# A decoder layer on one core: another order of work at the turn of the round, at the start and in the last half round

## Chip, core and metric

The program runs on one core of a Trainium2 chip. The metric is the device time of one execution in microseconds (us). The engines have these names in the rows: PE is TensorE (matrix products; PEld are its weight loads), DVE is VectorE, ACT is ScalarE, POOL is GpSimd, SP is SyncE, which issues most transfers.

## What is computed

A decoder layer over 16 batches of 256 tokens and 512 features, in float32: differential self-attention, attention over a context, and a mixture of experts.

```python
x = x + attn(layernorm(x), ...)        # 16 heads, 4 key/value heads, head size 32
#   lam  = exp(sum(lambda_q1 * lambda_k1)) - exp(sum(lambda_q2 * lambda_k2)) + LAMBDA_INIT
#   out  = (softmax(q1 k1) - lam * softmax(q2 k2)) @ v
#   mean, var over (heads, 2 * head size); out = (out - mean) * rsqrt(var + EPS)
#   then gn_w, gn_b, and the product with Wo
x = x + xattn(layernorm(x), ctx, ...)  # q, k, v from 256 x 256 weights, softmax, product with v
x = x + ffn(layernorm(x), ...)         # router, top 8 of 64 experts, SiLU gated products, 64 places each
```

## The kernel before

The program has two blocks: `attention`, which makes everything up to the routing, and `experts`. All waits and the order of the work are written out by hand. Each engine runs the same `body(r, rd)` for rounds -1 to 17. A round works on up to four batches at once: stage 1 (layer norm, queries, keys and values) of batch r + 1, stage 2 (self-attention in eight units of two heads) of batch r, stage 3 (output product, context attention) of batch r - 1 and stage 4 (routing) of batch r - 2. Rounds 2 to 14 have all four and run in a loop; the rounds around them have fewer (round 16 has stages 3 and 4 alone, round 17 stage 4). On VectorE, ScalarE and GpSimd a round is split into halves "a" and "b".

TensorE's work of a round is `unit(0)` to `unit(8)`: scores of a unit, then `weigh` (weights times values) of the unit two before, with `late(s)` turning the differences, and the other stages' products in between. Small square products ("turned" tiles: `dT`, `qT`, `pT`, `rT`, `xnT`, `keyT`) go through PSUM banks 4 and 5, sums (`kx`, `vx`, `route`, `wo`, `h`, `pv`, `gmean`, `gvar` and others) through banks 6 and 7. `turn_names` gives both orders; banks alternate, `begin` waits until the bank is free and counts `full` up when the product is done, and the reader counts `free` up. So the order of names decides which reader a product waits for: `wo0` takes the bank which `route0` had, `kx1` the bank which `gvar` had.

Around the turn of a round: `turn_queries(n)` turns two of the eight query blocks of the next batch; `scores([(0, 0)])` is the first half of the next unit 0; `mixed(n)` is the context attention's product `h0` or `h1`, which VectorE adds to `x1` and measures for the next layer norm. `gmv` holds the group statistics which VectorE makes of all eight units; TensorE's product `gmean` with the constant `heads` gives the mean, VectorE makes `gdev` (line 871), TensorE's product `gvar` at the start of the next round gives the variance, GpSimd raises it to the power -0.5 (`grs`) and VectorE scales and shifts `oT` with it (line 788, `gdone`); `output(t)` is the product of `oT` with `wo`.

At the start SP loads constants, the first `x`, the weights and the context, and stores rows of zeros from `pr` into spare rows of `out` (`spare_done`). ScalarE's first activation makes `lam`, which VectorE needs for `neglam`.

## Time and profile before

| | |
|---|---|
| median of three runs | 2006.82 us (1995.06 to 2008.66) |
| the profiled execution | 1996.16 us, span 1994.4 us |
| TensorE busy | 1781.8 us, 89% of the span |
| VectorE busy | 1316.0 us, 66% |
| ScalarE busy | 838.7 us, 42% |
| GpSimd busy | 710.4 us, 36% |
| mean granted clock of TensorE | 0.948 |

The span runs from the first to the last instruction. The experts' block fills the last 294 us of it, from about 1700. "Granted clock" is the share of TensorE's full speed which the chip gave: 1.00 is 2.4 GHz and 0.50 is 1.2 GHz. A busy time of an engine says nothing of what it waits for; for that the rows of a timeline give the idle time before an instruction and who ended it.

### The profile page before, as it was taken

What the parts mean: (1) busy time and instruction counts of PE and PEld (TensorE: products, weight loads), DVE (VectorE), ACT (ScalarE), POOL (GpSimd) and SP (SyncE); (2) the same over time, 40 slices, a digit from 0 to 9 for tenths busy, and PEclk for the clock granted to TensorE, in tenths of its full rate; (3) what the DMA queues carried; (4) which work ended last, traced back from release to release, by engine and by line L of the source; (5) the groups of instructions that cost most, each with busy time, mean ns of one, the idle gap of its engine ahead of it and who ended that gap; (6) DMA issues with size and microseconds to landing.
All of it is one profiled execution on the core that took longest, in us unless ns stands there. A gap on an engine that the chain in (4) does not pass through costs nothing. (4 is left out here: it accounts for less than half of the span.)

```text
span 1994.4 us, 29705 instructions
## 1 busy us (share of the span) xinstructions
PE 1781.8 (89%) x8866; PEld 923.1 (46%) x8866; DVE 1316.0 (66%) x3710; ACT 838.7 (42%) x2962; POOL 710.4 (36%) x903
## 2 busy tenths in 40 slices
PE   3789999999999999999999999999999785787886
PEld 1345555554545455555554555555555443222221
DVE  1566777777777777777777878787877655534333
ACT  0354545454545454545454545454545511122221
POOL 1344434343434344343434343433333310222332
PEclk9889999999999999999999999999999897888888
DMA  4000101010101010101010101010004052699883
GB/s 170 22 1 11 43 13 43 12 42 12 42 12 42 12 42 12 42 12 42 12 42 12 42 12 42 12 42 12 32 12 185 2 195 109 227 325 342 300 258 55
DMA packets 36163, 144.40 MB, mean 72 GB/s; under 512 B 3024, under 2 KB 3280, under 8 KB 31824
## 3 DMA queue, kind: packets, MB, share of 16 engines
q1 hardware_dynamic: 28944, 125.96, 16.8%
q0 software_dynamic: 7168, 17.83, 4.1%
q8 instruction: 24, 0.39, 0.1%
q14 instruction: 27, 0.22, 0.0%
HBM read 117.29 MB, written 26.48 MB: 72 GB/s over the span
## 5 line engine op out<-in xcount | busy, mean ns | idle before, releaser
L398 POOL TENSOR_SCALAR ex<-ex,rden 128x128 f32<-128x128 f32 (+1 forms) x512 | 406.1, 809 | 530.2 <-DVE cmul L662 530.2
L454 ACT ACTIVATE ex<-psum,low 128x128 f32<-128x128 f32 (+1 forms) x1024 | 417.2, 421 | 417.4 <-DVE low L653 417.4
L887 PE MATMUL psum<-wqkv_sb,xnT 128*128 128x512 f32 x768 | 354.4, 605 | 0.8 <-issue 0.8
L653 DVE TENSOR_REDUCE low<-psum 128x2 f32<-128x256 f32 (+1 forms) x512 | 260.0, 549 | 92.1 <-PE psum L917 92.1
L887 PE MATMUL psum<-wo_sb,oT 128*128 128x512 f32 x512 | 226.0, 595 | 2.1
L887 PEld LDWEIGHTS psum<-wqkv_sb,xnT 128*128 128x128 f32 x768 | 139.9, 192 | 154.2 <-issue 154.2
L454 ACT ACTIVATION_READ_ACCUMULATOR ex<-psum,low 128x1 f32 x1024 | 209.6, 205 | 0.0
L671 DVE SCALAR_TENSOR_TENSOR diff<-ex,cmul 128x128 f32<-128x128 f32 (+1 forms) x512 | 189.5, 431 | 25.6 <-POOL ex L398 25.4
L377 POOL TENSOR_SCALAR ve<-mv 128x1 f32<-128x1 f32 x96 | 25.8, 269 | 430.5 <-DVE mv L618 430.5
L462 ACT COPY diffT<-psum 128x384 f32<-128x384 f32 x256 | 112.6, 495 | 116.2 <-PE psum L897 114.1
L887 PEld LDWEIGHTS psum<-wo_sb,oT 128*128 128x128 f32 x512 | 94.8, 190 | 111.3 <-issue 111.3
L917 PE MATMUL psum<-kT,qT 32*128 32x256 f32 (+1 forms) x2048 | 139.3, 358 | 0.0
L897 PEld LDWEIGHTS psum<-tab,diff 128*128 128x128 f32 x768 | 90.7, 142 | 82.3 <-issue 56.0
L897 PE MATMUL psum<-tab,diff 128*128 128x128 f32 x768 | 109.8, 278 | 18.3 <-DVE diff L671 12.6
L887 PE MATMUL psum<-prT,vx 128*128 128x512 f32 x256 | 118.1, 605 | 0.7 <-ACT prT L472 0.7
L1189 POOL DMA_INDIRECT out<-y,to_idx x32 | 50.7, 1585 | 187.9 <-DMA out<-y,to_idx 138.5
L388 POOL TENSOR_TENSOR qk<-rope,rope 128x512 f32<-128x512 f32 (+1 forms) x96 | 104.3, 1086 | 34.1 <-DVE rope L644 34.1
L887 PE MATMUL psum<-kx,qx 128*128 128x512 f32 x256 | 115.2, 593 | 0.8 <-issue 0.8
L937 PE MATMUL psum<-diffT,v 128*64 128x256 f32 (+1 forms) x1024 | 114.9, 346 | 0.7 <-ACT diffT L462 0.7
L913 PE MATMUL psum<-tri_b,ident_b 128*128 128x256 bf16 x512 | 81.9, 279 | 30.5 <-ACT qT L472 16.8
L1286 DVE TENSOR_SCALAR sig<-eh 128x192 f32<-128x192 f32 x32 | 8.5, 267 | 138.5 <-ACT eh L1211 138.5
L1333 PE MATMUL psum<-w_slot,gxT 128*64 128x384 f32 x512 | 92.7, 506 | 1.3 <-ACT gxT L1207 1.3
(159 smaller groups left out, 2549.6 us busy)
## 6 DMA issues: line engine op xcount, KB each, us to landing
w_slot<-wexp SPq DMA_DIRECT2D x32, 2304.0 KB, 10.1
table<-row SPq DMA_DIRECT2D x16, 576.0 KB, 2.8
xt<-x SPq DMA_DIRECT2D x16, 512.0 KB, 3.5
ct<-ctx SPq DMA_DIRECT2D x16, 512.0 KB, 3.5
x<-x SPq DMA_DIRECT2D x16, 512.0 KB, 3.4
out<-x SPq DMA_DIRECT2D x16, 512.0 KB, 2.7
wqkv_sb<-wqkv SPq DMA_DIRECT2D x3, 1024.0 KB, 9.5
wo_sb<-wo SPq DMA_DIRECT2D x1, 2048.0 KB, 15.2
```

What stands on the lines that cost most here:

```text
L388: nc.gpsimd.tensor_tensor(qk[:, k // 3, lo:lo + n], rope1[:, k % 2, 0:n], rope2[:, k % 2, 0:n], ALU.add).then_inc(rope_sum, 1)
L398: ins = nc.gpsimd.tensor_scalar(ex[:, j % 2, 2 * h, s], ex[:, j % 2, 2 * h, s], rden[:, j % 2, k:k + 1], None, ALU.mult)
L454: ins = nc.scalar.activation(ex[:, j % 2, q, s], psum[:, q, s], ACT.Exp, bias=low[:, j % 2, k:k + 1], scale=-1.0, accum_out=den[:, j % 2, ...
L462: nc.scalar.copy(diffT[:, j % 2, h, :], ps[:, 0:3 * P]).then_inc(freed, 1)
L653: ins = vec.tensor_reduce(low[:, j % 2, at:at + 2], psum[:, 2 * h:2 * h + 2, t * P:P + 2 * t * P], AX.X, ALU.min)
L671: ins = vec.scalar_tensor_tensor(out=diff[:, j % 2, h, s], in0=ex[:, j % 2, 2 * h + 1, s], scalar=cmul[:, j % 2, 2 * t + h:2 * t + h + 1], ...
L887: return nc.tensor.matmul(out_, lhsT, rhs, start=start, stop=stop)
L897: ins = nc.tensor.transpose(ps[:, n * P:(n + 1) * P], piece, ident)
L913: nc.tensor.matmul(diagonal, ident_b[:, :], tri_b[:, :, :], start=True, stop=False, skip_group_check=True)
L917: ins = nc.tensor.matmul(psum[:, q, s], qT[rows, j, t * P:(t + 1) * P], kT[rows, j // 4, 0:(t + 1) * P], start=False, stop=(t == 1), skip_ ...
L937: ins = nc.tensor.matmul(ps[h * HD:(h + 1) * HD, k * P:T], v[:, k, g * HD:(g + 1) * HD], diffT[:, j % 2, h, k * T:k * T + T - k * P], star ...
L1333: ins = mm(hidden_ps[k % 2][s, :], gxT[k % 2][:, c, s], w13[:, h, c, :], start=(c == 0), stop=(c == KC - 1), skip_group_check=True)
```

## The change

At the turn of the round, TensorE turns the third query block after the scores and `weigh(7)`, and multiplies for the group mean ahead of the second mixed product; VectorE makes `gdev` before it adds that product. TensorE no longer waits for the last query copy at the end of the round. ScalarE takes exponentials ahead of the copy of the third block. Context values `vx1` come behind the first two turned weights. At the start `x` is loaded first, `lam`'s exponential waits for its operands alone, and `neglam` is made after VectorE's first half round; the wait for the spare rows' store stands ahead of the first context weights. In round 16 (`last`) the output products come before the routing, the turned keys after the context queries, and the sorting steps are spread otherwise. In full, with one line around each place:

```diff
@@ -92,2 +92,3 @@
     s1, s2, s3, s4 = (n in stages for n in (1, 2, 3, 4))
+    last = s3 and not s1 and not s2
     turns = [["rT0", "rT1"] * s4, ["xnT0", "xnT1"] * s1, ["keyT"] * s4, [], [], [], [], ["pT0", "pT1"] * s3, [], ["qT3"] * s1]
@@ -95,3 +96,5 @@
             ["kv0"] * s1 + ["qx0", "qx1"] * s3, ["qa1"] * s1 + ["x0", "x1"] * s3, ["qb1"] * s1 + ["x2", "x3"] * s3,
-            ["kv1"] * s1, ["vx1"] * s3, ["h0"] * s3, ["h1"] * s3 + ["gmean"] * s2]
+            ["kv1"] * s1, ["vx1"] * s3, ["h0"] * s3, ["gmean"] * s2 + ["h1"] * s3]
+    if last:
+        sums[0], sums[1] = ["gvar", "kx0", "kx1"], ["wo0", "wo1", "vx0", "route0", "route1"]
     for s in range(UNITS + 2):
@@ -284,4 +287,4 @@
 
-        sp.dma_start(tab[:, :], tabs).then_inc(consts_in, 16)
         sp.dma_start(xt[:, :, :], rows_of(x, 0)).then_inc(x_in, 16)
+        sp.dma_start(tab[:, :], tabs).then_inc(consts_in, 16)
         sp.dma_start(col[:, :], cols).then_inc(consts_in, 16)
@@ -438,4 +441,2 @@
     def _(act):
-        act.wait_ge(zeroed, 3)
-        act.wait_ge(spare_done, 16)
         act.wait_ge(made, 3)
@@ -483,2 +484,4 @@
             def context_weights(q):
+                if rd.first(3) and q == 0:
+                    act.wait_ge(spare_done, 16)
                 act.wait_ge(xmax, (r - 1) * 4 + (q + 1))
@@ -542,3 +545,4 @@
                 return
-            unit(2, gap2)
+            last = s3 and not s1 and not s2
+            unit(2, None if last else gap2)
             unit(3, gap3)
@@ -547,2 +551,4 @@
                 query(1)
+            if last:
+                gap2()
             unit(4)
@@ -557,5 +563,5 @@
             if s3:
-                halves(sums, "vx1", vx[:, 2:4, :])
                 for q in range(2):
                     halves(turns, f"pT{q}", prT[:, :, q * P:(q + 1) * P])
+                halves(sums, "vx1", vx[:, 2:4, :])
             if s2:
@@ -571,4 +577,4 @@
                 halves(turns, "qT1", qT[:, 2:4, :])
-                halves(turns, "qT2", qT[:, 4:6, :])
                 exponentials(UNITS, 0)
+                halves(turns, "qT2", qT[:, 4:6, :])
                 halves(turns, "qT3", qT[:, 6:8, :])
@@ -593,8 +599,9 @@
         vec.tensor_copy(keycol[:, :], tab[:, KEY0:KEY0 + TT]).then_inc(made, 1)
-        dve.wait_ge(lam_exp, 1)
 
-        vec.scalar_tensor_tensor(out=neglam[:, :], in0=lam[:, 1:2], scalar=LAMBDA_INIT, in1=lam[:, 0:1],
-                                 op0=ALU.subtract, op1=ALU.subtract).then_inc(made, 1)
-        dve.wait_ge(made, 5)
-        dve.wait_ge(zeroed, 3)
+        def constants_later():
+            dve.wait_ge(lam_exp, 1)
+            vec.scalar_tensor_tensor(out=neglam[:, :], in0=lam[:, 1:2], scalar=LAMBDA_INIT, in1=lam[:, 0:1],
+                                     op0=ALU.subtract, op1=ALU.subtract).then_inc(made, 1)
+            dve.wait_ge(made, 5)
+            dve.wait_ge(zeroed, 3)
 
@@ -763,2 +770,4 @@
 
+            last = s3 and not s1 and not s2
+
             def first_half():
@@ -793,2 +802,7 @@
                     halves(turns, "xnT1", xnT[:, 2:4, :])
+                if last:
+                    residual(0)
+                    residual(1)
+                    for t in range(TT):
+                        normalise(1, t, x1[:, t, :], xn2[:, t, :])
                 if s4:
@@ -804,3 +818,3 @@
                     choose()
-                if s3:
+                if s3 and not last:
                     residual(0)
@@ -810,9 +824,12 @@
                 for n in rd.stages:
-                    assert steps[n] == HALFWAY[n], (n, steps)
+                    assert steps[n] == HALFWAY[n] + (last and n == 3), (n, steps)
+                if rd.key == -1:
+                    constants_later()
             if "b" not in part:
                 return
-            if s3:
+            early, middle, late, end, rest_of = ([0], [1], [2, 3, 4, 5], [6], [7]) if last else ([0, 1, 2], [3], [4, 5], [6, 7], [])
+            if s3 and not last:
                 residual(1)
             unit(2)
-            if s3:
+            if s3 and not last:
                 for t in range(TT):
@@ -825,3 +842,3 @@
                 rope(2)
-            sort(0, 1, 2)
+            sort(*early)
             unit(4)
@@ -833,3 +850,3 @@
                 rope(4)
-            sort(3)
+            sort(*middle)
             lowest_context(2, 3)
@@ -844,6 +861,7 @@
             unit(7)
-            sort(4, 5)
+            sort(*late)
             unit(8)
-            sort(6, 7)
+            sort(*end)
             mixed(0)
+            sort(*rest_of)
             if s1:
@@ -858,9 +876,2 @@
                 ins.then_inc(gstat, 1)
-            mixed(1)
-            if s3:
-                if not rd.first(3):
-                    dve.wait_ge(row_done, (r - 1) * 16)
-                for t in range(TT):
-                    normalise(1, TT + t, x1[:, t, :], row[:, t, 0:D])
-            if s2:
                 ps, freed = filled(dve, sums, "gmean")
@@ -871,2 +882,8 @@
                 vec.tensor_tensor(gdev[:, :], gsq[:, :], gmv[:, :, 1], ALU.add).then_inc(gdev_in, 1)
+            mixed(1)
+            if s3:
+                if not rd.first(3):
+                    dve.wait_ge(row_done, (r - 1) * 16)
+                for t in range(TT):
+                    normalise(1, TT + t, x1[:, t, :], row[:, t, 0:D])
             for n in rd.stages:
@@ -1001,2 +1018,7 @@
                 context_k(1)
+            last = s3 and not s1 and not s2
+            if last:
+                pe.wait_ge(gdone, r)
+                output(0)
+                output(1)
             if s4:
@@ -1016,3 +1038,3 @@
                     product(f"route{t}", [[(rT[:, c, t * P:(t + 1) * P], wr_sb[:, c, :]) for c in range(KC)]], EXPERTS)
-            if s3:
+            if s3 and not last:
                 pe.wait_ge(gdone, r)
@@ -1020,7 +1042,6 @@
             late(1)
-            if s3:
+            if s3 and not last:
                 output(1)
 
-            unit(2)
-            if s4:
+            def turn_keys():
                 pe.wait_ge(row_in, r - 1)
@@ -1031,2 +1052,6 @@
                 ins.then_inc(done, 1)
+
+            unit(2)
+            if s4 and not last:
+                turn_keys()
             if s1:
@@ -1047,2 +1072,4 @@
                     product(f"qx{n}", [[(wx_sb[:, 0, t, n * P:(n + 1) * P], xn2[:, t, :]) for t in range(TT)]])
+            if last:
+                turn_keys()
 
@@ -1073,5 +1100,5 @@
             if s3:
-                context_v(1)
                 turn_weights(0)
                 turn_weights(1)
+                context_v(1)
             late(7)
@@ -1096,3 +1123,2 @@
                 turn_queries(1)
-                turn_queries(2)
                 emptied(pe, turns, "kT")
@@ -1104,5 +1130,4 @@
                 weigh(UNITS - 1)
-            if s3:
-                mixed(1)
             if s1:
+                turn_queries(2)
                 turn_queries(3)
@@ -1111,5 +1136,4 @@
                 product("gmean", [[(heads, gmv[:, :, 0])]], UNITS)
-            if s1:
-
-                emptied(pe, turns, "qT3")
+            if s3:
+                mixed(1)
             for ring in (turns, sums):
```

**TensorE, the end of the round in the loop**, from `weigh(7)` (`diffT,v`) to the branch back: `prT,vx` is the second mixed product, `tab,qk` are turned queries, `gmv,tab` is the group mean. Before:

```order
L937 MATMUL psum<-diffT,v 64x256 [waits bank6_free]
L937 MATMUL psum<-diffT,v 64x256
L937 MATMUL psum<-diffT,v 64x128 x2
L887 MATMUL psum<-prT,vx 128x512 [waits bank7_free]
L887 MATMUL psum<-prT,vx 128x512 x3
L241 REGISTER_ALU
L897 MATMUL psum<-tab,qk 128x128 [waits bank4_free]
L897 MATMUL psum<-tab,qk 128x128 x3
L241 REGISTER_ALU [waits gstat]
L887 MATMUL psum<-gmv,tab 128x8 [waits bank6_free]
L253 REGISTER_ALU
L272 REGISTER_ALU [waits bank4_free]
```

And now:

```order
L954 MATMUL psum<-diffT,v 64x256 [waits bank6_free]
L954 MATMUL psum<-diffT,v 64x256
L954 MATMUL psum<-diffT,v 64x128 x2
L914 MATMUL psum<-tab,qk 128x128 [waits bank5_free]
L914 MATMUL psum<-tab,qk 128x128 x3
L244 REGISTER_ALU
L914 MATMUL psum<-tab,qk 128x128 [waits bank4_free]
L914 MATMUL psum<-tab,qk 128x128 x3
L904 MATMUL psum<-gmv,tab 128x8 [waits bank7_free,gstat]
L244 REGISTER_ALU
L904 MATMUL psum<-prT,vx 128x512 [waits bank6_free]
L904 MATMUL psum<-prT,vx 128x512 x3
```

The mixed product stands last, behind two groups of turned queries and behind the wait for `gstat`; the branch's wait for the bank of the last queries is gone.

**VectorE, from the end of the round into the next**: `x<-psum,col` adds a mixed product, `st` and `mv` are its statistics, `row` the normalised rows, `gm` to `gdev` the group mean's four operations, and `low` the first minimum of the next round. Before, from the first normalised row:

```order
L623 TENSOR_SCALAR row<-x,mv,rstd 128x512 [waits rooted_later]
L622 REGISTER_ALU
L623 TENSOR_SCALAR row<-x,mv,rstd 128x512 [waits rooted_later]
L867 COPY gm<-psum 128x8 [waits bank6_full]
L253 REGISTER_ALU
L869 TENSOR_TENSOR gdev<-gmv,gm 128x8 [waits bank6_free]
L611 REGISTER_ALU
L870 TENSOR_TENSOR gsq<-gdev 128x8 [waits step2]
L611 REGISTER_ALU
L871 TENSOR_TENSOR gdev<-gsq,gmv 128x8 [waits step2]
L650 ISA
L653 TENSOR_REDUCE low<-psum 128x2 [waits head1_full]
```

And now, from the group statistics:

```order
L875 BN_AGGR gmv<-go 128x2 x7
L878 COPY gm<-psum 128x8 [waits bank7_full]
L880 TENSOR_TENSOR gdev<-gmv,gm 128x8 [waits bank7_free]
L618 REGISTER_ALU
L881 TENSOR_TENSOR gsq<-gdev 128x8 [waits step2]
L618 REGISTER_ALU
L882 TENSOR_TENSOR gdev<-gsq,gmv 128x8 [waits step2]
L766 SCALAR_TENSOR_TENSOR x<-psum,col,x 128x512 [waits bank6_full]
L256 REGISTER_ALU
L623 BN_STATS st<-x 128x6 [waits bank6_free]
L618 REGISTER_ALU
L625 BN_AGGR mv<-st 128x2 [waits step3]
```

The four operations stand ahead of the addition; the normalised rows and the minimum follow it directly.

**VectorE, the start of the program**: `st` and `mv` measure the first `x`, `xn` is its layer norm. Before:

```order
L593 COPY keycol<-tab 128x2
L596 SCALAR_TENSOR_TENSOR neglam<-lam 128x1 [waits lam_exp]
L616 BN_STATS st<-xt 128x6 [waits x_in,zeroed,made]
L618 BN_AGGR mv<-st 128x2 [waits step1]
L616 BN_STATS st<-xt 128x6
L618 BN_AGGR mv<-st 128x2 [waits step1]
L623 TENSOR_SCALAR xn<-xt,mv,rstd 128x512 [waits rooted_first] x2
```

And now:

```order
L599 COPY keycol<-tab 128x2
L623 BN_STATS st<-xt 128x6 [waits x_in]
L625 BN_AGGR mv<-st 128x2 [waits step1]
L623 BN_STATS st<-xt 128x6
L625 BN_AGGR mv<-st 128x2 [waits step1]
L630 TENSOR_SCALAR xn<-xt,mv,rstd 128x512 [waits rooted_first] x2
L634 COPY xnT<-psum 128x512 [waits bank5_full]
L603 SCALAR_TENSOR_TENSOR neglam<-lam 128x1 [waits lam_exp]
L649 TENSOR_TENSOR rope_62<-psum,tab 128x16x16 [waits bank6_full,zeroed,made]
```

`neglam` and the waits for `zeroed` and `made` moved behind the whole first layer norm.

## Rows read from the trace of the kernel before

**Rows 1.** Windows: stretch, length, busy us, granted clock, DMA share, GB/s; one round.

```profile
832.90:931.90 99.00, 94.88 (x492) 52.00 (x492) 74.94 (x215) 48.54 (x177) 39.28 (x52) 0.98 0.07 27
```

**Rows 2.** Timeline of TensorE over one turn: start, length, what, idle before.

```profile
832.59 0.38 PE L887 MATMUL psum<-gdev,tab 128*128 128x8 f32 x2 [1.71 <-DVE gdev L871]
...
920.21 1.09 PE L897 MATMUL psum<-tab,qk 128*128 128x128 f32 x8 [0.24 <-ACT diffT L462]
921.14 0.38 PE L913 MATMUL psum<-tri_b,ident_b 128*128 128x256 bf16 x2
...
922.31 0.87 PE L937 MATMUL psum<-diffT,v 128*64 128x256 f32 x8
923.11 3.70 PE L887 MATMUL psum<-prT,vx 128*128 128x512 f32 x8
...
928.37 0.61 PE L913 MATMUL psum<-tri_b,ident_b 128*128 128x256 bf16 x4 [1.00 <-ACT qT L472]
928.91 0.94 PE L917 MATMUL psum<-kT,qT 32*128 32x128 f32 x16
931.56 0.38 PE L887 MATMUL psum<-gdev,tab 128*128 128x8 f32 x2 [1.71 <-DVE gdev L871]
931.80 5.38 PE L887 MATMUL psum<-ct,wx_sb 128*128 128x512 f32 x8
...
941.94 1.90 PE L887 MATMUL psum<-wr_sb,rT 128*128 128x64 f32 x16
943.98 2.38 PE L887 MATMUL psum<-wo_sb,oT 128*128 128x512 f32 x5
```

**Rows 3.** Timeline of VectorE over the same turn.

```profile
922.45 1.02 DVE L653 TENSOR_REDUCE low<-psum 128x2 f32<-128x256 f32 x2 [1.33 <-PE psum L917]
...
924.24 0.64 DVE L857 BATCH_NORM_AGGREGATE gmv<-go 128x2 f32<-128x6 f32 x8
926.85 0.75 DVE L759 SCALAR_TENSOR_TENSOR x<-psum,col,x 128x512 f32<-128x512 f32 x1 [1.97 <-PE psum L887]
...
930.67 0.15 DVE L867 COPY gm<-psum 128x8 f32<-128x8 f32 x1
...
931.38 1.02 DVE L653 TENSOR_REDUCE low<-psum 128x2 f32<-128x256 f32 x2
...
941.14 1.02 DVE L653 TENSOR_REDUCE low<-psum 128x2 f32<-128x256 f32 x2 [0.17 <-PE psum L917]
942.14 0.69 DVE L627 COPY xnT<-psum 128x512 f32<-128x512 f32 x1
942.98 0.22 DVE L797 TENSOR_REDUCE rmx<-psum 128x1 f32<-128x64 f32 x1
```

**Rows 4.** Timeline of ScalarE, end of the first routing exponential.

```profile
943.64 0.19 ACT L492 ACTIVATION_READ_ACCUMULATOR pexp<-psum,rnm 128x1 f32 x1
```

**Rows 5.** Windows, behind the wait for `gdev`; the granted clock is third from the end.

```profile
932.00:935.00 3.00, 3.00 (x4) 1.21 (x4) 2.77 (x7) 1.72 (x8) 2.01 (x3) 0.50 0.46 175
```

**Rows 6.** Timeline of the start.

```profile
7.35 0.16 DVE L593 COPY keycol<-tab 128x2 f32<-128x2 f32 x1
...
24.36 1.28 ACT L442 ACT_TABLE_LOAD   x1 [24.36 <-DMA out<-pr]
...
26.09 0.69 DVE L616 BATCH_NORM_STATS2 st<-xt 128x6 f32<-128x512 f32 x1
...
30.01 1.94 PE L897 MATMUL psum<-tab,xn 128*128 128x128 f32 x8 [30.01 <-DVE xn L623]
```

**Rows 7.** The page's list of transfers: issues, KB each, us to landing.

```profile
wqkv_sb<-wqkv SPq DMA_DIRECT2D x3, 1024.0 KB, 9.5
```

**Rows 8.** Timeline of round 16: the affine of `oT`, output products, context queries.

```profile
1619.64 2.67 DVE L788 TENSOR_SCALAR oT<-oT,ga,gb 128x256 f32<-128x256 f32 x8
...
1627.28 13.97 PE L887 MATMUL psum<-wo_sb,oT 128*128 128x512 f32 x32
...
1644.79 5.40 PE L887 MATMUL psum<-xn,wx_sb 128*128 128x512 f32 x8 [3.32 <-DVE xn L623]
```

More of the change, by code:

```diff
@@ L283, in rows_of @@
             return a[bass.ds(i * T, T), :].rearrange("(t p) d -> p t d", p=P)
+        sp.dma_start(xt[:, :, :], rows_of(x, 0)).then_inc(x_in, 16)
         sp.dma_start(tab[:, :], tabs).then_inc(consts_in, 16)
-        sp.dma_start(xt[:, :, :], rows_of(x, 0)).then_inc(x_in, 16)
         sp.dma_start(col[:, :], cols).then_inc(consts_in, 16)
@@ L571, in body @@
                 halves(turns, "qT1", qT[:, 2:4, :])
+                exponentials(UNITS, 0)
                 halves(turns, "qT2", qT[:, 4:6, :])
-                exponentials(UNITS, 0)
                 halves(turns, "qT3", qT[:, 6:8, :])
@@ L858, in body @@
                 ins.then_inc(gstat, 1)
+                ps, freed = filled(dve, sums, "gmean")
+                vec.tensor_copy(gm[:, :], ps[:, 0:UNITS]).then_inc(freed, 1)
+                emptied(dve, sums, "gmean")
+                after(2, vec.tensor_tensor(gdev[:, :], gmv[:, :, 0], gm[:, :], ALU.subtract))
+                after(2, vec.tensor_tensor(gsq[:, :], gdev[:, :], gdev[:, :], ALU.mult))
+                vec.tensor_tensor(gdev[:, :], gsq[:, :], gmv[:, :, 1], ALU.add).then_inc(gdev_in, 1)
             mixed(1)
@@ L864, in body @@
                     normalise(1, TT + t, x1[:, t, :], row[:, t, 0:D])
-            if s2:
-                ps, freed = filled(dve, sums, "gmean")
-                vec.tensor_copy(gm[:, :], ps[:, 0:UNITS]).then_inc(freed, 1)
-                emptied(dve, sums, "gmean")
-                after(2, vec.tensor_tensor(gdev[:, :], gmv[:, :, 0], gm[:, :], ALU.subtract))
-                after(2, vec.tensor_tensor(gsq[:, :], gdev[:, :], gdev[:, :], ALU.mult))
-                vec.tensor_tensor(gdev[:, :], gsq[:, :], gmv[:, :, 1], ALU.add).then_inc(gdev_in, 1)
             for n in rd.stages:
```

## The prediction

> **What bounds the kernel now.** I read the windows by round first, then TensorE's timeline over the turn from one round to the next, then the same 25 us on VectorE and ScalarE, then the two ends. A full round takes 98.97 us (the product of `gdev` starts at 832.59 and again at 931.56 [rows 1, 2]); TensorE is busy for 94.88 of 99 us and its mean granted clock is 0.98 [rows 1]. So a round is TensorE's work with a few waits. The reader should see three things.
>
> First, the waits of the turn: 1.00 us for the last query copy at 928.37, 1.71 us for `gdev` at 931.56 [rows 2].
>
> Second, the clock. Right after those waits it is at the lower of its two levels (0.50, 1.2 GHz) from 932 to 935 [rows 5], and eight matmuls of `ct` take 5.38 us, where eight of `prT` take 3.70 [rows 2]. That costs 1.68 us in every round.
>
> Third, and this decides my forecast: VectorE. From 926.85, when the second mixed product is full, it has work without a real pause to 942.98, where it reads the routing sums [rows 3]. ScalarE's exponential of those sums ends at 943.83 and releases a bank, and the output product starts 0.15 us later, at 943.98 [rows 2, 4]. `wo0` takes the bank of `route0`, so the output product waits for that exponential. TensorE had finished the routing products by 943.84, and back-to-back groups start about 0.17 us before the modelled end of the one ahead: it lost 0.3 us. In the first 17 us of a round VectorE's queue and TensorE's are thus almost equally late.
>
> **Turn of the round, steady rounds.** Before: turn queries 1 and 2, scores, weigh 7, mixed 1, turn queries 3, group mean. After: turn queries 1, scores, weigh 7, turn queries 2 and 3, group mean, mixed 1. Step by step from 920.21, where queries 1 are turned and nothing has moved yet:
> - Turning queries 2 no longer stands before the scores. Eight transposes took 0.93 us (920.21 to 921.14), so four take 0.47 and scores and weigh 7 come 0.47 us earlier; weigh 7 starts at 921.84 instead of 922.31 [rows 2].
> - VectorE's minimum moves from 922.45 to 921.98, and the eight group statistics, which ended at 924.88, end at 924.41 [rows 3].
> - TensorE has turned queries 2 and 3 by about 923.5 and then waits for `gstat` until 924.54: a new wait of 1.0 us. Queued behind it are the mean's product and mixed 1.
> - The mean takes 0.24 us, so mixed 1 starts at 924.78, not 923.11: 1.67 us later. VectorE's addition, which followed that start by 3.74 us (923.11, 926.85), moves to 928.52 [rows 2, 3].
> - VectorE does the mean's four small operations in the shade of mixed 1. They took 0.71 us (930.67 to 931.38) [rows 3] and are gone from behind it. So its first minimum of the next round starts at 928.52 + (931.38 - 926.85 - 0.71) = 932.34, against 931.38: **0.96 us later**.
> - TensorE runs mixed 1 for some 3.5 us and the next scores from 928.31. These last 1.4 us, so the product of `gdev` comes at 929.75, 1.8 us earlier than now. The copy wait (1.00) and the `gdev` wait (1.71) are gone, as the change says.
>
> What is late next: everything TensorE needs from VectorE's queue. The second half of the context keys needs the bank that VectorE's `gve` frees, at 933.4 instead of 932.5; TensorE is there at 931.8 and waits some 1.7 us. Then the affine of `oT`, the minimum, the `xnT` copy and the routing maximum run in the same order, 0.96 us late. There was slack of 0.17 us ahead of the minimum at 941.14, and the maximum at 942.98 came 0.15 us after the copy ended, where neighbours overlap by 0.1 [rows 3]; that takes up about 0.5 us. The output product then starts at 943.98 + 0.47 = 944.45. TensorE would be ready at about 942.1, so 2.3 us of waiting stand where 0.3 stood. From there on nothing differs, so a round becomes **0.47 us longer**, and the lower clock ahead of it no longer matters, since TensorE waits there anyway. Thirteen turns (rounds 1 to 13 into the next) are of this kind: 13 x 0.47 = +6.1.
>
> I checked this by its bounds. Below: if VectorE's queue had unseen slack, the round would lose both waits and the slow `ct` products, 1.00 + 1.71 + 1.68 = 4.4 less the new 1.0, so -3.4. Above: +0.96 if none of the slack is there, and 1.68 on top when the lower clock falls behind the new wait. I take +0.47, since the rows give each step.
>
> For the clock I add +3.4: twice 1.68, for two of thirteen rounds. The new waits at the keys (1.7) resemble the present one; the lower clock they bring passes where TensorE waits anyway and shortens the wait at `wo0`. Only where they bring none can the 2.3 us wait be followed by it.
>
> **Other edits inside rounds.** Turned weights 0 and 1 ahead of context values 1, with their copies swapped too: TensorE's waits there go, but the next turn waits for a copy which ScalarE makes in the same unbroken chain of exponentials and copies; 0, and a loss of up to 0.2 if that chain is cut. Exponential ahead of the copies of queries 2 and 3: hidden under mixed 1; 0. The stores and loads behind `h1` start 1.7 us later, well ahead of their use; 0. Rounds -1 and 0 have no mixed product: there the scores come 0.47 earlier and the last copy's wait goes, -1.5 for both together. Round 14 into 15 has no `x` work on VectorE, so its queue isn't late and TensorE keeps what the `gdev` wait cost, -1.8.
>
> **Start.** `spare` rows are stored with a wait for the 16 landings, behind all weight loads. ScalarE waits for that store until 24.36, VectorE waits for `lam`, and the first statistics start at 26.09 although its constants were done at 7.51 [rows 6]. Afterwards nothing stands between: `x` is loaded ahead of the tables, `lam`'s user comes after the first copy, and statistics start at about 7.5. TensorE's first transposes move from 30.01 to 11.4 [rows 6]: **-18.6**. The cover: the first product needs the first third of `wqkv` a few us later; these loads were issued from 2.2 us and landed after 9.5 us in the median [rows 7], so at about 12, and each later third is wanted one product after the other. Bounds: -18.6, and -16 should a third land 2.5 us late. The wait for the store moves to round 1, long after.
>
> **Last half round** (round 16, no `x`, no self-attention). The output products go ahead of the routing. They start now at 1627.28, while the affine is done at 1622.31 [rows 8]; by the same reckoning as above it ends about 0.6 us later, so they start at 1623.1. After a wait of 3 us I give them 13.8 + 1.7 and an end at 1638.6. Then turned rows, context values and routing, 4.6 us as now, and `qx` starts at 1643.3 and not 1644.79, at full clock (3.6 us) and not in 5.40 [rows 8]: -3.3. Against it, context values 1 now stand between the turned weights, where TensorE had time before them: four matmuls of that kind, estimated at half of eight of `prT`, take back up to 1.8. Net **-1.5**, between -5 and +1. Sorting six times behind the weights is covered by the two mixed products.
>
> **The sum.** The profiled execution took 1996.2 us (span 1994.4 and 1.8 around it). -18.6 - 1.5 + 6.1 - 1.8 - 1.5 + 3.4 = -13.9, so **1982 us**. The median of the three runs is 2006.8, and one of them (1995.1) agrees with the profiled one: against the median it is -1.2%, against the profiled execution -0.7%.
>
> **Rivals.**
> - *The turn is won after all.* TensorE's waits go and the clock stays up, VectorE's queue being no bound. For it: 94.88 of 99 us busy. Against it: the 0.15 us between ScalarE's end and the output product [rows 2, 4]. A time of 1996.2 - 18.6 - 14 x 3.4 - 3 = 1927. Chance 0.10.
> - *The turn gives nothing and costs nothing* (VectorE's slack is just 1 us, the clock is as now): 1996.2 - 18.6 - 3 = 1975, chance 0.22.
> - *The lower clock falls behind the new wait in every round.* The 2.3 us wait at `wo0` is longer than the 1.71 that precedes it today, and behind it TensorE is the bound: 13 x 1.68 = 21.8 in place of 3.4, so 2001. Chance 0.20. The Trainium skill (TensorE: Matmul & The Clock Gate, on the second failure mode, cycling through PSUM banks) says that short idle times between groups of matmuls can make the clock swing; that is this rival's side, and rows 5 show one such swing per round.
> - *Slower than before: the lower clock comes twice in a round and feeds VectorE's queue.* It would come behind the wait at the keys and again behind the one at `wo0`. The point from which it decides is 941.8, where VectorE reads the second scores: if slow matmuls end them later than that, the queue gets the whole delay. Against it: they would end at 939.3 at full clock and at 941.0 with one slow stretch. Its price is 13 x (0.96 + 2 x 1.68) = 56, so 1996.2 - 18.6 - 3 + 56 = 2031. Chance 0.04.
> - My forecast: 0.44.
>
> **Numbers.** From 1962, which takes in half way to the first rival, to 2004, which holds the third. Within 1% is what a measurement of this kernel can't tell from no change; the bound is 1986.8 by the median. Forecast and the 1975 case lie below it but the forecast only by 4.6 us, so of its 0.44 I give 0.23 to faster: 0.10 + 0.22 + 0.23 = 0.55. The other 0.21 and the third case (0.20) make same 0.41; slower 0.04.
>
> **What would show it.** Right: first transposes at 11 to 12 us; mixed 1 starts behind a wait for `gmv` of about 1 us; no wait for `gdev`; a wait of 2 us or more ahead of the output product, released by ScalarE; rounds of 99.2 to 100. Wrong: no wait ahead of the output product or rounds under 98 us (first rival), `ct` products at 3.6 us and output products slowed in each round (third), first transposes after 14 us.

## The result and the profile after

| | before | after |
|---|---|---|
| median, measured side by side (12 runs each) | 2002.21 us (1992.69 to 2009.62) | 1985.33 us (1971.39 to 1993.74) |
| the profiled execution | 1996.16 us | 1979.35 us, span 1977.6 us |
| TensorE busy | 1781.8 us | 1754.8 us |
| mean granted clock | 0.948 | 0.959 |

The ratio is 0.990, 95% interval 0.988 to 0.992: 17 us less. The page of the changed kernel, from its parts on busy time and on groups of instructions (busy, mean ns of one | idle before them, and what ended most of it):

```profile
span 1977.6 us, 29703 instructions
...
PE 1754.8 (89%) x8866; PEld 910.9 (46%) x8866; DVE 1312.0 (66%) x3710; ACT 827.7 (42%) x2962; POOL 708.7 (36%) x903
...
L904 PE MATMUL psum<-wo_sb,oT 128*128 128x512 f32 x512 | 230.7, 605 | 33.8 <-ACT pexp L495 28.9
```

The last row is the output product. Before the change the same row read `226.0, 595 | 2.1`. The whole program's waits at this product were 2.1 us and are 33.8 us, 28.9 of them for ScalarE's exponential of the routing. That is the wait which [rows 2] and [rows 4] made one expect.

The turn of a steady round on TensorE (start, length, what, in brackets the idle time before it and who ended it):

```profile
902.76 0.39 PE L904 MATMUL psum<-gmv,tab 128*128 128x8 f32 x2 [0.73 <-DVE gmv L875]
903.00 3.68 PE L904 MATMUL psum<-prT,vx 128*128 128x512 f32 x8
...
907.92 0.39 PE L904 MATMUL psum<-gdev,tab 128*128 128x8 f32 x2
908.16 1.96 PE L904 MATMUL psum<-ct,wx_sb 128*128 128x512 f32 x4
...
911.68 1.98 PE L904 MATMUL psum<-ct,wx_sb 128*128 128x512 f32 x4 [1.55 <-DVE gve L779]
...
918.43 1.90 PE L904 MATMUL psum<-wr_sb,rT 128*128 128x64 f32 x16
...
922.54 7.11 PE L904 MATMUL psum<-wo_sb,oT 128*128 128x512 f32 x16 [2.22 <-ACT pexp L495]
```

Against [rows 2]: the 1.00 us for the last query copy and the 1.71 us for `gdev` are gone, and eight `ct` matmuls take 3.9 us and not 5.38. In their place stand three waits: 0.73 us for the group statistics, 1.55 us for `gve`, 2.22 us for the routing's exponential. VectorE over the same stretch, beside [rows 3]:

```profile
902.06 0.64 DVE L875 BATCH_NORM_AGGREGATE gmv<-go 128x2 f32<-128x6 f32 x8
903.18 0.17 DVE L878 COPY gm<-psum 128x8 f32<-128x8 f32 x1 [0.48 <-PE psum L904]
...
906.72 0.75 DVE L766 SCALAR_TENSOR_TENSOR x<-psum,col,x 128x512 f32<-128x512 f32 x1 [2.77 <-PE psum L904]
...
910.54 1.01 DVE L660 TENSOR_REDUCE low<-psum 128x2 f32<-128x256 f32 x2
...
920.03 1.01 DVE L660 TENSOR_REDUCE low<-psum 128x2 f32<-128x256 f32 x2
920.96 0.67 DVE L634 COPY xnT<-psum 128x512 f32<-128x512 f32 x1
921.56 0.21 DVE L811 TENSOR_REDUCE rmx<-psum 128x1 f32<-128x64 f32 x1
```

From the addition (906.72) to the routing maximum VectorE pauses for 0.75, 0.22 and 0.46 us only, the first and the last of these for roots which GpSimd makes; before the change the same three pauses were 0.76, 0.22 and 0.46, with 0.17 more ahead of the minimum at 941.14 [rows 3]. The pause of 1.97 us ahead of the addition in [rows 3] has grown to 2.77, plus 0.48 ahead of `gm`: VectorE waits longer where nothing is urgent and is later where something is.

The windows of one round, and of the stretches before and behind the new wait (length, busy of the five engines, and third from the end the granted clock):

```profile
905.00:1004.00 99.00, 93.23 (x491) 51.18 (x490) 74.62 (x214) 47.75 (x177) 39.19 (x52) 1.00 0.08 27
...
921.00:924.00 3.00, 1.46 (x4) 0.77 (x5) 2.93 (x12) 2.01 (x11) 0.00 (x0) 1.00 0.00 0
924.00:927.00 3.00, 3.00 (x9) 1.33 (x8) 2.72 (x15) 2.08 (x10) 1.88 (x3) 1.00 0.00 0
```

TensorE is busy for 93.23 us of the 99 and not 94.88 [rows 1]: the slow stretch of [rows 5] is gone, 1.65 us of work less, and a round takes 98.94 us where it took 98.97. So the clock's gain went entirely into new waits.

The start on TensorE, beside [rows 6], and round 16, beside [rows 8]:

```profile
10.82 1.94 PE L914 MATMUL psum<-tab,xn 128*128 128x128 f32 x8 [10.82 <-DVE xn L630]
...
1597.87 16.89 PE L904 MATMUL psum<-wo_sb,oT 128*128 128x512 f32 x32 [3.05 <-DVE oT L797]
...
1619.24 3.67 PE L904 MATMUL psum<-xn,wx_sb 128*128 128x512 f32 x8
...
1633.31 1.09 PE L914 MATMUL psum<-tab,pr 128*128 128x128 f32 x8 [2.33 <-DVE pr L858]
1634.24 3.41 PE L904 MATMUL psum<-wx_sb,ct 128*128 128x256 f32 x8
...
1674.26 0.37 PE L1339 MATMUL psum<-tab,rowf 64*128 64x64 f32 x1 [12.50 <-DVE rowf L1277]
```

Cut at three points that each profile has, the two executions compare as follows, in us. The points are the product of `gdev` in round 1, the same in round 16, and the experts' first product (of `rowf`).

| stretch | before | after | difference |
|---|---|---|---|
| to round 1's `gdev` product | 142.9 | 119.8 | -23.1 |
| from there to round 16's | 1473.6 | 1469.2 | -4.4 |
| from there to the experts' first product | 80.8 | 85.3 | +4.5 |
| the experts | 297.1 | 303.3 | +6.2 |

The diff doesn't touch the experts' code, and that stretch was between 291.1 and 314.1 us over the profiles of this study. I read nothing from it; why it varies is open.

### The profile page after: what moved, and what is told of

It reads as the page before. It is cut to its first block and busy times, and to the rows that moved or that the text cites. A ratio compares the mean times of both kernels' runs of the same rounds, so it can differ in the third digit from the quotient of the medians.

```text
span 1977.6 us, 29703 instructions
## 1 busy us (share of the span) xinstructions
PE 1754.8 (89%) x8866; PEld 910.9 (46%) x8866; DVE 1312.0 (66%) x3710; ACT 827.7 (42%) x2962; POOL 708.7 (36%) x903
## 5 line engine op out<-in xcount | busy, mean ns | idle before, releaser
L904 PE MATMUL psum<-wo_sb,oT 128*128 128x512 f32 x512 | 230.7, 605 | 33.8 <-ACT pexp L495 28.9
L707 DVE TENSOR_TENSOR x<-x,psum 128x512 f32<-128x512 f32 x32 | 22.0, 687 | 122.3 <-PE psum L904 122.3
## 6 DMA issues: line engine op xcount, KB each, us to landing
w_slot<-wexp SPq DMA_DIRECT2D x32, 2304.0 KB, 10.7
```

Of the source, the lines that this page charges most:

```text
L904: return nc.tensor.matmul(out_, lhsT, rhs, start=start, stop=stop)
```

## The experiments

The theory from the two profiles: the start brings everything; the turn swaps waits for waits, since the chain of VectorE, GpSimd and ScalarE behind the second mixed product bounds the first 17 us of a round. Rivals: the new order of the context values, which I had priced at nothing, does something; the last half costs what the turn gives. All ratios are to the kernel before, timed on the same chip beside each run.

**One part alone.** `e1` is the kernel before with the edits of the start (`x` loaded first, `neglam` later, the store's wait in round 1):

```diff
-        dve.wait_ge(lam_exp, 1)
...
+                if rd.key == -1:
+                    constants_later()
```

> The kernel before with the edits at the start alone. Theory (the change's gain is the start's): first transposes at about 10.8 us instead of 30.0, rounds of 98.97 us as before, 18 to 20 us off the total, ratio about 0.990. Rival (the turn of the round gives a good part of the gain): half of that at most here, because the loads still hold the start back.

Measured: 0.9921 (0.9899 to 0.9943), 1986.4 us. First transposes at 10.7, round 1's `gdev` product at 122.2; rounds and the stretch of round 16 (80.9) as before.

`e2` has the turn alone, with the order of the context values and everything else as before:

```diff
-                turn_queries(2)
...
-            if s3:
-                mixed(1)
             if s1:
+                turn_queries(2)
                 turn_queries(3)
...
+            if s3:
+                mixed(1)
```

> The kernel before with the turn of the round alone (third query block behind the scores, group mean ahead of mixed 1, no wait for the last query copy, VectorE's four operations ahead of the addition). Theory (VectorE's queue takes back what TensorE's two waits give): rounds of 99.0 to 99.5 us, waits of about 1.5 us for gve and 2.2 us for pexp, total within 8 us of before. Rival (the turn is won once the clock stays up): rounds under 98 us and 14 us or more off.

Measured: 1.012 (1.007 to 1.017), 2029.2 us. So alone it makes the kernel slower. Its rounds take 100.6 to 102.35 us. The same wait as in the changed kernel, and what follows it, on TensorE and in the windows:

```profile
960.52 8.80 PE L904 MATMUL psum<-wo_sb,oT 128*128 128x512 f32 x16 [2.21 <-ACT pexp L495]
```

```profile
962.00:965.00 3.00, 3.00 (x5) 1.35 (x4) 2.72 (x15) 2.06 (x10) 1.90 (x3) 0.50 0.00 0
```

The lower clock (0.50, 1.2 GHz) now falls behind the wait for `pexp`, where TensorE waits for nobody: 8.80 us for what takes 7.11. The output product's row of the page shows the sum:

```profile
L904 PE MATMUL psum<-wo_sb,oT 128*128 128x512 f32 x512 | 256.3, 659 | 30.8 <-ACT pexp L495 28.9
```

256.3 us and not 226.0, with the same 28.9 us of waiting as in the changed kernel.

`e3` has round 16's edits alone (the `last` branches):

```diff
+            if last:
+                pe.wait_ge(gdone, r)
+                output(0)
+                output(1)
```

> The kernel before with the other order of round 16 alone. My prediction: 1.5 us off. What the two traces suggest instead: from the product of gdev in round 16 to the experts' first product 4 to 5 us more, so the total 0 to 5 us longer. Rival (the longer tail of the changed kernel came from the experts and not from here): this stretch as before within 1 us.

Measured: 0.9953 (0.9921 to 0.9985), so the 0 to 5 us more that the two profiles had suggested did not come. From round 16's `gdev` product to the experts it takes 76.2 us and not 80.8:

```profile
1621.27 13.90 PE L905 MATMUL psum<-wo_sb,oT 128*128 128x512 f32 x32
...
1639.64 3.67 PE L905 MATMUL psum<-xn,wx_sb 128*128 128x512 f32 x8
```

`qx` runs at full clock, 3.67 us and not the 5.40 of [rows 8], and starts 24.6 us behind round 16's `gdev` product and not 28.3, which is 3.7 us earlier.

`e4` has only the order of the context values and of their copies:

```diff
             if s3:
-                context_v(1)
                 turn_weights(0)
                 turn_weights(1)
+                context_v(1)
```

> The kernel before with context values 1 behind the first two turned weights, and their copies swapped, alone. By my prediction rounds stay 98.97 us. By the changed kernel's trace, where the turned differences are copied 0.31 us earlier against the output product, rounds of 98.6 to 98.7 us here, if nothing else holds them. In round 16 up to 1.8 us more ahead of mixed 0.

Measured in one execution: 2004.6 us, no ratio. Its rounds take 98.6 us, from the sixth on every third one 99.7; so the order is worth about 0.3 us of a round. The stretch of round 16 takes 84.3 and not 80.8 us. Its two kinds of rounds show what the slow stretch of [rows 5] is worth. TensorE at the start of a round of the first kind, and of the second:

```profile
731.08 0.38 PE L905 MATMUL psum<-gdev,tab 128*128 128x8 f32 x2 [1.71 <-DVE gdev L889]
731.32 5.38 PE L905 MATMUL psum<-ct,wx_sb 128*128 128x512 f32 x8
...
743.50 1.95 PE L905 MATMUL psum<-wo_sb,oT 128*128 128x512 f32 x4
...
928.35 0.38 PE L905 MATMUL psum<-gdev,tab 128*128 128x8 f32 x2 [1.71 <-DVE gdev L889]
928.59 3.68 PE L905 MATMUL psum<-ct,wx_sb 128*128 128x512 f32 x8
...
940.18 8.80 PE L905 MATMUL psum<-wo_sb,oT 128*128 128x512 f32 x16 [1.25 <-ACT pexp L495]
```

With slow `ct` products the output product follows without idle time; with fast ones TensorE gains 1.70 us and waits 1.25 us for `pexp`. From the `gdev` product to the output product it is 12.42 us in the first kind and 11.83 in the second. So the slow stretch ahead of that point costs 0.59 us, not 1.68. And in the second kind the lower clock comes behind that wait instead, where it costs all.

**What decides whether the clock falls.** `e5` is the changed kernel with that order put back, `e6` the kernel before with the turn and that order, the start and the last half as before.

> The changed kernel with context values 1 and their copies in the old order, all else as changed. Theory (the turn leaves a wait of 2.2 us ahead of the output product, and without the 0.3 us that the values' order gives, the lower clock falls behind that wait): rounds of 100.6 to 102.3 us as in the run of the turn alone, 20 to 40 us more than the changed kernel, so 2005 to 2025. Rival (the edits only add up): rounds of 99.2 us, 4 us more than the changed kernel, 1989.

> The kernel before with the turn and the new order of context values 1, start and last half round as before. Theory: rounds of 98.94 us with no low clock in them, as in the changed kernel, so the total within 6 us of before and 25 us under the run of the turn alone. Rival (the quiet rounds of the changed kernel come from its start, which shifts everything by 20 us): rounds of 100 us and more here too.

Measured: `e5` 1.0023 (0.9996 to 1.0051) with rounds of 99.0 at first and then 100.6 to 102.3; `e6` 0.9980 (0.9952 to 1.0007) with rounds of 98.95 to 98.98 from the third on. The page's row of the output product in each, `e5` and then `e6`:

```profile
L904 PE MATMUL psum<-wo_sb,oT 128*128 128x512 f32 x512 | 255.2, 657 | 33.9 <-ACT pexp L495 29.0
```

```profile
L904 PE MATMUL psum<-wo_sb,oT 128*128 128x512 f32 x512 | 226.1, 595 | 30.9 <-ACT pexp L495 29.0
```

The waits are equal, the products 29 us apart. So two edits, on TensorE and on ScalarE, that swap a product with two groups of transposes (and their copies) are worth 1.2% of the time (`e5` against the changed kernel's 0.9902, `e2` against `e6`), of which 0.3 us a round is work and the rest is whether the clock falls behind the 2.2 us wait. What about the earlier order brings it down is open: the wait, and TensorE's work in the rows right ahead of it, are the same in both.

**What the new wait hangs on.** `e7` takes VectorE's statistics of the next `x` out of its busy stretch and makes them in the pause ahead of the second mixed product:

```diff
                 if s1:
-                    dve.wait_ge(x_in, (r + 1) * 16 + 16)
-                    for t in range(TT):
-                        measure(0, t, xt[:, t, :])
...
+            measure_input(r + 2)
             mixed(1)
```

> The changed kernel with VectorE's statistics of the next x (four operations, 1.9 us) moved from its queue at the start of the round into its pause ahead of the addition of mixed 1. Theory (VectorE's queue is what the output product waits for): the wait for pexp falls from 2.2 to about 0.4 us, rounds of about 97.1 us, 20 to 25 us off the changed kernel, so 1961 to 1966, if the lower clock stays away. Rival (TensorE or ScalarE bound the round): the wait moves elsewhere and rounds stay at 98.9.

Measured: 0.9889 (0.9844 to 0.9935). Rounds of 98.5, every third 100.0, where I had expected 97.1. The wait shrank only to 1.80 us. VectorE and GpSimd show why:

```profile
913.28 1.66 POOL L408 TENSOR_TENSOR grs<-gve,half 128x8 f32<-128x8 f32 x1 [1.36 <-DVE gve L788]
...
915.23 0.59 POOL L382 TENSOR_TENSOR rstd<-ve,half 128x1 f32<-128x1 f32 x1
...
915.85 0.55 DVE L639 TENSOR_SCALAR xn<-xt,mv,rstd 128x512 f32<-128x512 f32 x1 [0.46 <-POOL rstd L382]
```

The roots of `x` stand behind the group root in GpSimd's queue, so VectorE saved the statistics and waited for the roots. "VectorE's queue alone" fell: the chain is VectorE and GpSimd in turn.

`e8` makes the same edit to the kernel before, where nothing much should wait for that chain:

> The kernel before with the same statistics moved ahead of its addition of mixed 1, where VectorE pauses 1.97 us. Theory (before the change TensorE and VectorE are equally late, TensorE through the gdev wait and the slow ct products): rounds shorten by 0.3 us only, 4 us off the total. Rival (VectorE alone bounds the old round too): rounds shorten by the full 1.9 us, 25 us off.

Measured: 1.0007 (0.9979 to 1.0036), rounds of 98.89 to 98.95. What VectorE saves is worth nothing there.

`e10` goes on from `e7`: GpSimd takes the roots of `x` in the pause too, and VectorE normalises `x` ahead of the reciprocals:

```diff
                 root(1, r - 1, 2)
+            if rd.key in (-1, 0, 1) or ...:
+                root(0, r + 2, 0)
+                root(0, r + 2, 1)
+            if s3:
                 root(1, r - 1, 3)
...
-                if s2:
-                    reciprocals(0)
                 if s1:
...
                         normalise(0, t, xt[:, t, :], xn[:, t, :])
+                if s2:
+                    reciprocals(0)
```

> The changed kernel with the next x measured in VectorE's pause ahead of mixed 1, its two roots made by GpSimd there too instead of behind the group's root, and its normalisation ahead of the reciprocals. Theory as corrected by the last run (the chain behind the wait at the output product is VectorE and GpSimd in turn: group root, then the roots of x): the wait for pexp falls from 2.2 to under 0.5 us and rounds to 96.7 to 97.5 us where no low clock falls; 15 to 30 us under the changed kernel, so 1955 to 1970. Rival (VectorE's own work alone): as the last run of this kind, 98.5.

Measured: 0.9776 (0.9741 to 0.9811), 1959.4 us: faster than the kernel before, and its interval lies below the changed kernel's too. Rounds of 96.81 to 96.87 us. The wait for `pexp` is gone; that for `gve` is still there. The roots and the order of the reciprocals were moved together, so what each is worth is not shown. TensorE, and a window of 98 us:

```profile
895.01 1.98 PE L919 MATMUL psum<-ct,wx_sb 128*128 128x512 f32 x4 [1.55 <-DVE gve L792]
...
901.76 1.90 PE L919 MATMUL psum<-wr_sb,rT 128*128 128x64 f32 x16
...
903.80 7.11 PE L919 MATMUL psum<-wo_sb,oT 128*128 128x512 f32 x16
```

```profile
886.00:984.00 98.00, 94.21 (x494) 51.85 (x495) 75.39 (x219) 48.93 (x181) 39.03 (x52) 1.00 0.08 27
```

**All but one part.** `e9` is the changed kernel with the old turn, `e11` with the old last half, `e12` without the turn and without the new order of the values (the start and the last half on the kernel before).

> The changed kernel with the old turn of the round; start, values' order and last half round as changed. Theory (the turn gives nothing: one kind of wait for another): rounds of 98.6 and 99.7 us mixed, as in the run of the values' order alone, and a total within 5 us of the changed kernel, 1980 to 1990. Rival (the quiet rounds without the low clock are worth something against this): 10 us or more above the changed kernel.

> The changed kernel with round 16 in the old order. Theory from the run of this edit alone (4.6 us shorter from gdev of round 16 to the experts' first product): 3 to 6 us above the changed kernel. Rival from comparing the two profiles (80.8 us there before, 85.3 after the change): 4 us below it.

> The kernel before with the edits at the start and in round 16 alone, no turn and no new values' order. Theory (in the end these two carry the whole gain, and the turn with the values' order comes out even): rounds of 98.95 us, ratio to before 0.987 to 0.990, the same as the changed kernel within its interval. Rival: the turn with the values' order is needed, ratio 0.993 or above.

| | ratio | to round 1's `gdev` | rounds to 16 | to the experts | experts |
|---|---|---|---|---|---|
| changed kernel | 0.9902 (0.9882 to 0.9923) | 119.8 | 1469.2 | 85.3 | 303.3 |
| `e9`, old turn | 0.9845 (0.9801 to 0.9888) | 122.0 | 1472.5 | 80.3 | 311.0 |
| `e11`, old last half | 0.9893 (0.9851 to 0.9934) | 119.8 | 1469.2 | 83.4 | 314.1 |
| `e12`, start and last half | 0.9862 (0.9832 to 0.9892) | 124.3 | 1473.7 | 76.3 | 305.7 |

Without the turn the time is no worse: the intervals of `e9` and `e12` lie level with or below the changed kernel's. And the last half depends on the turn. Without the turn it shortens the stretch from round 16's `gdev` product to the experts: 80.8 to 76.2 (`e3`), 80.9 to 76.3 (`e1` to `e12`), 84.3 to 80.3 (`e4` to `e9`; the start, which `e9` has besides, leaves this stretch as it was). With the turn it lengthens it: 83.4 to 85.3 (`e11` to the changed kernel), 78.7 to 80.8 (`e2` to `e5`, which has the start besides). In the changed kernel its output products are slow (16.89 us, the row at 1597.87 above; 13.90 in `e3` and `e12`), behind a wait of 3.05 us for VectorE which `e3` and `e12` don't have; from 1598 to 1601 the granted clock is 0.50 there. `e11`, with the new order of values, shows the second part of the cost:

```profile
1632.59 1.09 PE L914 MATMUL psum<-tab,pr 128*128 128x128 f32 x8 [2.33 <-DVE pr L858]
```

Where the order is the old one (`e12`), that idle time is 0.46 us; the four matmuls of context values 1 stand ahead of it there. That order costs 3.5 to 4.9 us of the stretch in the four pairs that differ in it alone (`e4` against before, `e9` against `e12`, the changed kernel against `e5`, and `e6`, 83.6, against `e2`).

## Why the prediction came out as it did

I forecast 1982 us, in a range of 1962 to 2004, with 0.55 for faster and 0.41 for the same. Measured: 1985.3 us, 0.98% less: just inside the 1% below which I had called it the same. Against the kernel before timed beside it the gain was 17 us; my sum said 14. The waits of the likeliest case came as forecast, but its sum is off in both directions, and the rounds' and the last half round's terms by their whole size or more. That the total came close is in part luck: of the profiled executions' -16.8 us, +6.2 is the experts' stretch, which the change doesn't touch; the rest is -23.0 where my terms make -13.9.

**Start: right, a little short.** -18.6 forecast. The first transposes moved by 19.2, from 30.01 to 10.82; the cover by the weight loads didn't bind. Together with rounds -1 and 0 I had -20.1, and 23.1 was gained at round 1: 20.7 of it with the start alone (`e1`), 2.2 with the turn alone (`e2`, 140.7), where I had -1.5. `e1` shows the start as the part that carries the result (-0.8% of -1.0%).

**Waits of the turn: right.** Forecast and found: 1.0 and 0.73 for the group statistics; 1.7 and 1.55 at the context keys; 2.3 and 2.22 at the output product, released by ScalarE; the two old waits gone. My sign of rounds of 99.2 to 100 us did not come (98.94). What decided my forecast, the 0.15 us between ScalarE's end and the output product in [rows 2, 4], held. But I had called VectorE's work from 926.85 to 942.98 "without a real pause" and put the lateness down to its queue. Two of its rows in that stretch are:

```profile
929.94 0.81 DVE L623 TENSOR_SCALAR row<-x,mv,rstd 128x512 f32<-128x512 f32 x1 [0.76 <-POOL rstd L379]
...
936.55 0.60 DVE L623 TENSOR_SCALAR xn<-xt,mv,rstd 128x512 f32<-128x512 f32 x1 [0.46 <-POOL rstd L379]
```

It waits for GpSimd's roots in both. That this matters is what `e7` and `e10` showed.

**The round: the term of +0.47 was mis-sized; the step that failed is "turned weights 0 and 1 ahead of context values 1 ... 0".** A round took 98.94 and not 99.44, so thirteen turns brought about 0 and not +6.1. With the clock it is +1.6, not +9.5: from round 1's output product to round 14's went 1286.2 us before and 1287.8 now. Of the 0.5 us, 0.3 are that edit: `e4` shows rounds of 98.6, not 98.97. ScalarE's copies there, before:

```profile
1009.06 0.60 ACT L472 COPY vx<-psum 128x512 f32<-128x512 f32 x1
1009.52 1.11 ACT L472 COPY prT<-psum 128x512 f32<-128x512 f32 x2
1010.78 0.97 ACT L462 COPY diffT<-psum 128x384 f32<-128x384 f32 x2
```

and after:

```profile
987.61 1.08 ACT L473 COPY prT<-psum 128x512 f32<-128x512 f32 x2
988.55 0.63 ACT L473 COPY vx<-psum 128x512 f32<-128x512 f32 x1
989.03 0.91 ACT L463 COPY diffT<-psum 128x384 f32<-128x384 f32 x2
```

`diffT` is copied 66.80 us after the output product's start before (943.98) and 66.49 us after it in the changed kernel (922.54): the first of the three starts at the same point in both (65.1 us), and the two ahead of `diffT` take 1.72 us in the old order and 1.42 in the new. The next `weigh` needs `diffT`; that the 0.3 us of the round come by this way is read from these rows, not tried by itself. I had looked at who waits for the values and not at who waits for the copy behind them. The remaining 0.2 us were mis-sized steps of VectorE's chain. From an output product to the next round's first minimum it took 86.37 us (845.01 to 931.38) and takes 86.94 (823.60 to 910.54): 0.57 later and not 0.96, of which the values' order explains 0.31. From the minimum to the output product it took 12.60 and takes 12.00: 0.60 us of slack, where I had 0.5. `e2`, which has the turn and the old order, agrees: its rounds with 8.80 us of output product take 100.9 to 100.95, which less the 1.69 us of low clock is 99.2 to 99.3.

Round 14 into 15 came as forecast: from output product to output product it took 97.90 us and takes 95.93, -2.0 where I had -1.8. Round 15 into 16 has no term in my sum at all. Before and after:

```profile
1536.70 7.11 PE L887 MATMUL psum<-wo_sb,oT 128*128 128x512 f32 x16
...
1616.47 0.59 PE L887 MATMUL psum<-gdev,tab 128*128 128x8 f32 x2 [4.20 <-DVE gdev L871]
```

```profile
1513.13 7.10 PE L904 MATMUL psum<-wo_sb,oT 128*128 128x512 f32 x16
...
1588.96 0.29 PE L904 MATMUL psum<-gdev,tab 128*128 128x8 f32 x2
```

The wait of 4.20 us for `gdev` is gone, a new one of 1.59 us for the group statistics stands ahead of it, and the stretch is 3.9 us shorter (79.77 to 75.83). That is most of the -4.4 in the table.

**The clock: the third rival's mechanism is real, and my term of +3.4 was too high.** I gave it to two of thirteen rounds at 1.68. Only the first full rounds were long (100.38 and 99.14), some 1.6 us. But `e2` and `e5` do just what the rival says: the lower clock falls behind the `pexp` wait, 8.80 us for 7.11, and costs 29 to 30 us over the program, more than the 21.8 I had priced, since in some rounds it is low for nearly twice as long. The Trainium skill (TensorE: Matmul & The Clock Gate, on the failure mode of cycling through PSUM banks) warns of such swings where TensorE is often idle for short times between groups of matmuls; `e2` agrees with it (0.50 behind 2.21 us), and the changed kernel and `e6` don't (1.00 behind 2.22 us). I had no ground in the trace of before to tell the two apart, and that the changed kernel escaped it hangs on the values' order, to which I had given nothing: there the forecast was lucky.

**Last half: right in direction without the turn, wrong with it.** -1.5 forecast, from -3.3 for the clock and the order and +1.8 for the values. The first was too small without the turn (-4.6 in `e3`) and of the wrong sign with it (+1.9 against `e11`): the output products ran 3.0 us longer behind the wait of 3.05 us, at the lower clock for a part; the wait I had named, and 1.7 us for the clock in it. The second was too small: the values' order costs 3.5 to 4.9 us in this stretch. Found: +4.5 where -1.5 was forecast. Part of this is the 3.9 us of the turn before, given back: TensorE reaches round 16's `gdev` product earlier and then waits for VectorE. From round 15's output product to the experts it is 160.6 us before and 161.1 now.

**The rivals.** *The turn is won after all* fell in the changed kernel; `e10` shows what it needs, the statistics and roots of `x` out of the chain, and then a round of 96.8 us. *The turn gives nothing and costs nothing* is, on the rounds alone, what came: the rounds before and after are equal to 0.03 us, though by other terms than its condition: VectorE's slack was 0.60 us and not 1, and the values' order paid for 0.31 us more. *Slower* came in `e2`, by 1.2%, by the third rival's mechanism and not by the one I gave it.

Open: what in the order of the values keeps the clock up; why the experts' stretch varies by 20 us.

## What to carry to other kernels

When a wait of the bounding engine is moved, follow the queue that feeds it until it meets the next bank or buffer: here 2.7 us of waiting and 1.65 us of slow clock turned into 4.5 us of waiting (0.73, 1.55, 2.22), because a chain over VectorE and GpSimd bounded the same stretch, and only taking work off that chain (`e10`) brought the gain out. Shorten the chain on both of its engines; half of it moved gives almost nothing (`e7`). Test parts in pairs too: the turn cost 1.2% alone (1.007 to 1.017) and nothing with the swapped order of the values beside it (0.995 to 1.001).

## What the runs showed of the hardware

The granted clock is not a function of the wait ahead: a wait of 2.2 us at the same place with the same neighbours was followed by 1.2 GHz in nearly every round of `e2` and `e5` and in none of the steady rounds of the changed kernel and of `e6`, whose rounds are 98.9 to 99.0 us long. In `e4`, `e7` and `e9` it came every third round: rounds of 98.6 (98.5 in `e7`), then one of 99.7 (100.0). Waits of 1.71 and 1.25 us in one round of `e4` went with full speed after the first and 1.2 GHz after the second, though in the other rounds the first brings 1.2 GHz.

GpSimd's power takes 1.66 us on 128x8 and 0.59 us on 128x1, in the rows of `e7`: on a chain with VectorE such a queue matters as much as VectorE's.
